# Splitting the attention output straight from PSUM on ScalarE and VectorE instead of through an SBUF copy on GpSimd

## The edit

The full-precision SBUF copy `a_full` of the attention output is gone. ScalarE's two activations (64 partitions, 256 columns each) now read `ps_av` and write the high half directly; two subtractions of the same shape on VectorE read `ps_av` again and write the low half. GpSimd's cast and subtraction (128 partitions, 256 columns each) are gone. TensorE's next product into `ps_av`, and the output projection, now wait for VectorE's subtraction; before, the next product waited for ScalarE's copy. In VectorE's turn the new work stands behind the remainder of the transposed probabilities and ahead of the late projection remainders.

```diff
@@ -257,7 +257,6 @@
         ptl = [sb(f"probT_l{i}", [P, 2, HEADS, P], F32R) for i in range(2)]
         ah = [sb(f"attnT_h{i}", [P, KC, GRP * P], F32R) for i in range(2)]
         al = [sb(f"attnT_l{i}", [P, KC, GRP * P], F32R) for i in range(2)]
-        a_full = sb("attnT_full", [P, KC, P])
         oT = shared.oT[:].rearrange("p (k t) -> p k t", k=KC)
 
         ps_s = ps("ps_scores", [P, 2, 2, 2 * P])
@@ -294,17 +293,16 @@
         w_high, w_low = signal("w_high", range(4)), signal("w_low", range(4))
         xT_high = signal("xT_high", kinds["x"])
         qk_low, v_low = signal("qk_low", kinds["qk"]), signal("v_low", kinds["v"])
-        top_made, bias_made, recip_made, pt_low = (
-            signal(n, turns) for n in ("top_made", "bias_made", "recip_made", "pt_low"))
+        top_made, bias_made, recip_made, pt_low, av_low = (
+            signal(n, turns) for n in ("top_made", "bias_made", "recip_made", "pt_low", "av_low"))
 
         xT_full = signal("xT_full", kinds["x"])
         qk_high, v_high = signal("qk_high", kinds["qk"]), signal("v_high", kinds["v"])
-        exp_made, pt_high, av_full = (signal(n, turns) for n in ("exp_made", "pt_high", "av_full"))
+        exp_made, pt_high, av_high = (signal(n, turns) for n in ("exp_made", "pt_high", "av_high"))
         out_full, w1_high, w2T_high = signal("out_full", kinds["o"]), signal("w1_high", range(4)), signal("w2T_high", range(2))
 
         half_set, rstd_made = signal("half_set", [0]), signal("rstd_made", groups)
         xT_low, prob_made = signal("xT_low", kinds["x"]), signal("prob_made", turns)
-        av_high, av_low = signal("av_high", turns), signal("av_low", turns)
 
 
         w1_turns, w2T_turns = (NBLK - 11, NBLK - 10, NBLK - 7, NBLK - 6), (NBLK, NBLK + 1)
@@ -420,7 +418,7 @@
                 G = group(g)
                 pe.wait_ge(*v_low.at(0 if G == MEM else G, 1))
                 pe.wait_ge(*pt_low.at(g))
-                pe.wait_ge(*av_full.at(g - 1))
+                pe.wait_ge(*av_low.at(g - 1))
                 for c2 in range(KC):
                     vc = slice(c2 * P, (c2 + 1) * P)
                     i = matmul_split(e, ps_av[:, c2], [(vh[par][:, at + kb, vc], vl[par][:, at + kb, vc]) for kb in range(2)],
@@ -497,13 +495,14 @@
                                      scale=1.0 / DH ** 0.5, accum_out=sm[:, 2, h:h + 1])
                 i.then_inc(*exp_made(g))
 
-            def copy_av(g):
+            def round_av(g):
+                G, cols = group(g), rows_in_group(g)
                 act.wait_ge(*av_done.at(g))
-                act.wait_ge(*av_low.at(g - 1))
+                act.wait_ge(*out_done.at(before(G), KC - 1))
                 for half in range(2):
                     r = slice(half * DH, (half + 1) * DH)
-                    i = e.activation(a_full[r], ps_av[r, :, half * P:(half + 1) * P], ACTF.Copy)
-                i.then_inc(*av_full(g))
+                    i = e.activation(ah[slot(G)][r, :, cols], ps_av[r, :, half * P:(half + 1) * P], ACTF.Copy)
+                i.then_inc(*av_high(g))
 
             def round_w1(n):
                 k, cols = n // 2, slice((n % 2) * (HID // 2), (n % 2 + 1) * (HID // 2))
@@ -529,7 +528,7 @@
                 if a in turns:
                     soft(a)
                 if a - 3 in turns:
-                    copy_av(a - 3)
+                    round_av(a - 3)
                 for kind, *key in late + output_at(a):
                     do[kind](*key)
                 if a in w1_turns:
@@ -617,6 +616,15 @@
             def rest_pt(g):
                 dve.wait_ge(*pt_high.at(g))
                 e.tensor_tensor(ptl[g % 2][:], ps_pt[:], pth[g % 2][:], ALU.subtract).then_inc(*pt_low(g))
+
+            def rest_av(g):
+                G, cols = group(g), rows_in_group(g)
+                dve.wait_ge(*av_high.at(g))
+                for half in range(2):
+                    r = slice(half * DH, (half + 1) * DH)
+                    i = e.tensor_tensor(al[slot(G)][r, :, cols], ps_av[r, :, half * P:(half + 1) * P],
+                                        ah[slot(G)][r, :, cols], ALU.subtract)
+                i.then_inc(*av_low(g))
 
             def rest_w2T(k):
                 dve.wait_ge(*w2T_high.at(k))
@@ -648,6 +656,8 @@
                     do[kind](*key)
                 if a - 2 in turns:
                     rest_pt(a - 2)
+                if a - 3 in turns:
+                    rest_av(a - 3)
                 for kind, *key in late:
                     do[kind](*key)
                 if 0 <= a and G < NGRP and j == 0:
@@ -678,15 +688,6 @@
                 p, sm = pr[g % NPR], small[g % NPR]
                 pool.wait_ge(*recip_made.at(g))
                 e.tensor_tensor(p[:], p[:], sm[:, 3].unsqueeze(2).broadcast_to([P, HEADS, 2 * P]), ALU.mult).then_inc(*prob_made(g))
-
-            def halve_av(g):
-                G, cols = group(g), rows_in_group(g)
-                pool.wait_ge(*av_full.at(g))
-                pool.wait_ge(*out_done.at(before(G), KC - 1))
-                e.tensor_copy(ah[slot(G)][:, :, cols], a_full[:]).then_inc(*av_high(g))
-                pool.wait_ge(*av_high.at(g))
-                e.tensor_tensor(al[slot(G)][:, :, cols], a_full[:], ah[slot(G)][:, :, cols],
-                                ALU.subtract).then_inc(*av_low(g))
 
             def rest_w1(n):
                 k, cols = n // 2, slice((n % 2) * (HID // 2), (n % 2 + 1) * (HID // 2))
@@ -711,8 +712,6 @@
                         rest_x(*key)
                 if 0 <= a and a % GRP == 0 and a // GRP + 3 < NGRP:
                     root(a // GRP + 3)
-                if a - 3 in turns:
-                    halve_av(a - 3)
                 if a - 1 in w1_turns:
                     rest_w1(w1_turns.index(a - 1))
```

## The program it belongs to

```python
x = x + attn(layernorm(x), ...)      # attention, a memory MLP with one gradient step, a gated merge
x = x + ffn(layernorm(x), ...)       # mixture of 8 experts, top 2

def _swa(x_in, wq, wk, wv, wo):      # x_in: 8 sequences of 64 memory rows + 1024 tokens, 256 wide, 4 heads
    ...
    mask = (j <= i) & (j > i - WINDOW)             # WINDOW = 128
    logits = jnp.einsum('bhqd,bhkd->bhqk', q, k) / np.sqrt(dh).astype(np.float32)
    attn = jax.nn.softmax(jnp.where(mask, logits, NEG), axis=-1)
    out = jnp.einsum('bhqk,bhkd->bhqd', attn, v)
    return out.transpose(0, 2, 1, 3).reshape(B, S, D) @ wo.T
```

## Baseline

| | before |
|---|---|
| median of 3 | 2547.04 us (2547.02 to 2547.8) |
| profiled execution | 2547.02 us, span 2545.2 us |
| PE busy over the span | 2428.3 us, 95% |
| DVE / ACT / POOL busy over the span | 1764.3 (69%) / 1286.1 (51%) / 1415.2 us (56%) |
| busy from 191 to 255 us, inside attention (64 us) | PE 60.73, DVE 49.00, ACT 48.46, POOL 39.68 us |
| granted TensorE clock in that stretch | 1.00 |

### Its profile

One profiled execution on the slowest core, in us unless ns is written; L12 is line 12 of the kernel. 1 busy time (PEld: TensorE's weight loads), 2 busy tenths in 40 slices (PEclk: granted clock), 3 DMA queues, 4 the chain that ended last, 5 costly groups with the idle time before them and its releaser, 6 DMA issues. The chain is left out here.

```text
span 2545.2 us, 41152 instructions
## 1 busy us (share of the span) xinstructions
PE 2428.3 (95%) x15649; PEld 2160.6 (85%) x15649; DVE 1764.3 (69%) x3705; ACT 1286.1 (51%) x2259; POOL 1415.2 (56%) x940
## 2 busy tenths in 40 slices
PE   6999999899999999999999979999999969999998
PEld 5888888688889998888889967777777769999998
DVE  5777776577677766767676666766666656777765
ACT  3777778644444444444444335656556523444333
POOL 2556566656666666666666624666666543433333
PEclk8999999999999999999999989999999979999999
DMA  3122221520000000101000032223222134444441
GB/s 121 61 90 78 76 76 58 211 94 28 26 26 26 26 26 26 34 26 30 26 26 21 28 110 77 95 96 98 77 78 71 37 126 133 134 144 129 156 137 56
DMA packets 135285, 190.34 MB, mean 75 GB/s; under 512 B 13426, under 2 KB 103959, under 8 KB 134960
## 3 DMA queue, kind: packets, MB, share of 16 engines
q1 hardware_dynamic: 121264, 157.27, 19.2%
q0 software_dynamic: 13824, 30.44, 3.6%
HBM read 123.13 MB, written 72.12 MB: 77 GB/s over the span
## 5 line engine op out<-in xcount | busy, mean ns | idle before, releaser
L2113 POOL TENSOR_TENSOR m_hl<-m_hf,m_hh 128x512 fp32r<-128x512 f32 x112 | 168.8, 1518 | 146.2 <-ACT m_hh L1776 146.2
L2474 POOL DMA_INDIRECT out<-e_ys,slot_token x80 | 83.0, 1038 | 233.4 <-DVE e_ys L2430 223.2
L680 POOL TENSOR_TENSOR prob<-prob,softmax_small 128x1024 f32<-128x1024 f32 x65 | 124.4, 1914 | 117.8 <-DVE softmax_small L615 117.8
L104 PE MATMUL e_ps_y<-r_w_h,e_hl 128*128 128x256 f32 x640 | 181.1, 283 | 0.0
L104 PE MATMUL e_ps_y<-r_w_l,e_hh 128*128 128x256 f32 x640 | 179.0, 280 | 0.0
L104 PE MATMUL e_ps_y<-r_w_h,e_hh 128*128 128x256 f32 x640 | 178.9, 280 | 0.0
L823 POOL DMA_INDIRECT xbuf_d<-xn,scatter_rows x128 | 151.3, 1182 | 46.5 <-issue 38.1
L2363 ACT ACTIVATE e_hf<-e_ps_z,e_b 128x640 f32<-128x640 f32 x128 | 101.8, 795 | 148.0 <-PE e_ps_z L104 147.6
L104 PE MATMUL e_ps_z<-slotsT_h,w_l 128*128 128x320 f32 x512 | 159.5, 312 | 1.1 <-DVE slotsT_l L2408 1.1
L104 PE MATMUL e_ps_z<-slotsT_l,w_h 128*128 128x320 f32 x512 | 159.3, 311 | 0.0
L104 PE MATMUL e_ps_z<-slotsT_h,w_h 128*128 128x320 f32 x512 | 159.3, 311 | 0.0
(11 more groups left out here) (306 smaller groups left out, 9078.3 us busy)
## 6 DMA issues: line engine op xcount, KB each, us to landing
shared_x<-in_x SPq DMA_DIRECT2D x32, 512.0 KB, 4.9
shared_xT<-xT_d SPq DMA_DIRECT2D x64, 256.0 KB, 4.7
new_w1T<-in_W SPq DMA_DIRECT2D x16, 1024.0 KB
new_w2T<-in_W SPq DMA_DIRECT2D x16, 1024.0 KB, 5.9
xbuf_d<-new_w1T SPq DMA_DIRECT2D x16, 650.0 KB, 8.0
slots<-xbuf_d SPq DMA_DIRECT2D x15, 650.0 KB, 7.1
xn_d<-xn SPq DMA_DIRECT2D x32, 256.0 KB, 2.5
xT_d<-shared_xT SPq DMA_DIRECT2D x32, 256.0 KB, 2.6
```

What stands on the lines that cost most here:

```text
L104: i = e.matmul(out, a, b, start=first and not onto and n == 0, stop=last and n == len(terms) - 1, skip_group_check=onto)
L680: e.tensor_tensor(p[:], p[:], sm[:, 3].unsqueeze(2).broadcast_to([P, HEADS, 2 * P]), ALU.mult).then_inc(*prob_made(g))
L2113: e.tensor_tensor(hl[:, t, 0:N], hf[(HC * C + t) % NZ][:, 0:N], hh[:, t, 0:N], ALU.subtract).then_inc(*h_low(C, t))
L2474: e.indirect_dma_start(io["out"], bass.IndirectOffsetOnAxis(ap=token[i % 2][:, b:b + 1], axis=0), ys[:, b], None, bounds_check=NT - 1, oob ...
```

## A guess before measuring

TensorE was taken to set the pace while attention runs. 7 us of added waiting over 14 groups, less 2.5 us of gains, gave +4.5 us: 2551.5 us, range 2543 to 2559.

## Measured

The edit cost 0.8% of the run time.

| | before | changed |
|---|---|---|
| median | 2547.03 us | 2568.98 us |
| lowest to highest (4 runs each) | 2545.49 to 2547.8 us | 2565.03 to 2570.8 us |
| VectorE busy, 191 to 255 us | 49.00 us | 56.15 us |
| ScalarE busy, 191 to 255 us | 48.46 us | 47.41 us |
| GpSimd busy, 191 to 255 us | 39.68 us | 28.51 us |

The changed kernel takes 1.008 times as long, 95% interval 1.0067 to 1.0092. The medians of the four runs are 22 us apart; over all 17 timed executions of the changed kernel the median is 2566.92 us, and the ratio of 1.008 stands for some 20 us.

What follows compares the result with a forecast made beforehand.

Steps and rivals of the forecast that it cites:

- GpSimd's load does not set when its chain starts: Input split, once per group: GpSimd starts after VectorE's reciprocal, so taking 0.40 and 0.7 us operations off it brings nothing forward.
- the pair's price: VectorE, in front of the value remainder: the two half-width subtractions from PSUM were estimated at 0.8 us together.
- VectorE's lateness in the groups: Four-block groups: remainder 0.2 us late, growing over three turns to 0.5 us at the reciprocal, lengthening TensorE's input-split wait.
- VectorE's later work, pushed by over 1 us: Later in the same turn on VectorE: this delay was claimed to meet no TensorE wait.
- the gain at the end of the phase: Mostly near the end of attention, and at the last output projection: 2.5 us taken off the time.
- the last output projection loses a step: Last output projection, waiting 2.12 us behind copy, round and subtraction: one step fewer, 0.5 us gained.
- the wait for probabilities: TensorE's 5 waits for scaled probabilities, 2.6 us, mostly near the end where GpSimd is back to back: about 2 us goes.
- the groups' term: TensorE's wait for the input split: 14 groups times 0.5 us, 7 us lost.

## Afterwards

### Why the prediction was wrong

The change moved the low half of the attention output to VectorE, and the kernel went from 2547.03 to 2568.98 us. Forecast were 2551.5 us, within 2543 to 2559. Over more executions of the changed kernel the median is 2566.92 us, 1.008 times the kernel before, so the loss is 20 to 22 us.

**Main cause.** The attention phase runs in turns, one per block of 128 tokens, four to a group. The pair of subtractions lengthened a serial ring between two engines of which neither is full (VectorE 56.15, ScalarE 47.41 us busy in 64 us), and at the end of the phase it closed one that had been open. ScalarE does the exponentials and, behind them, the attention output's high half; VectorE does the pair, which needs that half, and only then its other work and the next block's maxima; the next exponentials need those maxima. With the pair the ring is 6.61 us, up from 6.34 us, where TensorE's turn is 6.18 us, and 5.36 us at the end of the phase where the turns had been 3.9 to 4.9 us. Twelve groups lose 11.3 us and the last twelve turns 8.4 us, 6.6 us of it in the seven turns of 5.36 us. What shows it as the cause: with VectorE's normalisation moved ahead of the pair, the same instructions took 2553.24 us, turns of 6.61 us shrank to 5.96 us and a group from 27.66 to 26.60 us (26.58 us with the same move in the kernel before), while the end of the phase kept its 5.36 us; and in the kernel before, a dummy of 1.53 us put at the pair's place, holding nothing of TensorE's, gave turns of 7.29 us, 6.05 us at the end of the phase, and 2610.49 us.

**Right: GpSimd's load does not set when its chain starts.** The forecast said that freeing GpSimd of its 0.40 and 0.7 us operations would not bring forward its splitting of the normalised input into halves, which TensorE waits for once a group. That wait was 14.9 us before and 16.0 us after, and GpSimd just idled longer for VectorE's reciprocal (4.07 in place of 1.80 us in one such turn).

**Right: the pair's price.** Forecast 0.8 us, measured 0.86 us.

**Right in kind, too small and in another wait: VectorE's lateness in the groups.** The forecast followed a delay of 0.2 us that the softmax inherits, to an estimated 0.5 us a group, 7 us over 14 groups (the trace has 13 such waits, which makes 6.5 us), and put it into TensorE's wait for the input split. Measured were 0.99 us a group, 11.3 us over twelve. That wait grew by 1.1 us in all; the loss lies in one that the forecast did not have, for the value remainder, the low half of the value projection, whose PSUM bank TensorE needs for its next transposes: 10.6 us, up from 0.8 us, 0.70 us of it in one group of the steady part. It comes earlier in the group and so takes up most of the lateness before the other wait is reached. The forecast had parts of the ring in hand, even that VectorE's 1.64 us idle came from ScalarE, but it estimated how the delay grows instead of closing the circle and comparing it with TensorE's turn. Closed, the kernel before already turns in 6.34 us against TensorE's 6.18 us. With the ring shortened by moving the normalisation, the kernel before falls to 2543.47 us (0.9984 times its own time, 0.9974 to 0.9993), which speaks for a small price of the ring before the change. That VectorE's later work, pushed by over 1 us, meets no TensorE wait was right: in a steady group TensorE's only waits over 0.1 us are the two named.

**Wrong: the gain at the end of the phase.** This is the step that failed. The forecast took off 2.5 us, since GpSimd, back to back there, would be relieved and the last output projection loses a step. The last projection did gain, 2.12 to 1.75 us of wait. But the last twelve turns went from 52.9 to 61.3 us, 8.4 us lost where 2.5 us were to be gained. In the kernel before nothing that VectorE did in those turns waited for ScalarE's attention copy, so its maxima ran ahead of it; the pair made that tie, and the turn became 1.98 + 0.79 + 0.88 + 1.71 = 5.36 us. Relieving GpSimd did not show, as the wait for probabilities, which was to lose about 2 us, rose from 2.6 to 4.3 us. This error of sign, 11 us, is more than half of the miss of 17.5 us; the groups' term is another 4 us of it.

**Not the main cause: the longer hold of the attention tile.** With TensorE's wait moved from ScalarE's copy to GpSimd's later cast, the kernel before took 2549.07 us (ratio 1.0007, 0.9997 to 1.0017). It lost 1.3 us, all in the last three turns of the phase, where the changed kernel loses 1.8 us; that much of the loss may be the hold. Nor is it VectorE's load alone: with only ScalarE's rounding moved ahead of its exponentials, the changed kernel took 2550.67 us with the same work on every engine.

The Trainium skill (Perfetto Trace Analysis, Optimization Strategy) says to find the gaps on the engine that is being optimised and to determine what semaphore ends them. Here that leads to the value remainder on VectorE: TensorE's wait for it grew from 0.8 to 10.6 us. By the Trainium skill (Perfetto Trace Analysis, Identifying the Most-Contended Engine) that engine is the one with the highest occupancy, where TensorE is judged by its arithmetic rate or by the share of time that its weight loads take. In the kernel before this points at TensorE, whose weight loads filled 52.24 and whose products 60.73 of the 64 us; what the change moved was a ring of two engines at 77% and 76% in that stretch.

### What to carry to other kernels

Before work is put on an engine because it idles there, write down the ring through it: follow the next turn's first operation back, across engines, to this turn's first, add the starts' distances, and compare the sum with the turn of the engine that sets the pace. An operation that needs another engine's last product of the turn, and stands ahead of this engine's first product of the next, lengthens the ring by its duration, less the wait that it fills, however idle both engines are. Do it for every stretch of the phase, the end above all: a ring that the steady turns nearly hide is bare where the turns are short, and the cure may be only an order, as independent work moved into the wait (the normalisation here) brought the changed kernel from 1.008 to 1.0026 times the kernel before, some 14 of 20 us.

### What the runs showed of the hardware

A VectorE subtraction with two SBUF inputs, 32 partitions by 144 columns, mostly took 0.30 us, and 1.23 us (300.61 to 301.84) where GpSimd's 128x512 subtractions ran beside it, until 301.68 us; three in a row took 1.53 us beside GpSimd's cast, which itself took 0.53 in place of 0.40 us. The pair of the change, which reads one input from PSUM, took 0.85 or 0.86 us in all 65 blocks. This agrees with the Trainium skill (SBUF — State Buffer, SBUF: two separate sides), by which a VectorE operation with two SBUF inputs and a GpSimd operation that reads SBUF take turns at a shared pair of ports for whole instructions.

The start of the first block's attention copy, ahead of which the change affects nothing, differed by 3.5 us between the two profiled runs (71.02 and 67.53 us). In the run of before TensorE was granted 0.83 and 0.84 of full speed from 30 to 40 us and from 60 to 70 us, so partly 1.2 GHz; in the changed kernel's run 1.00, all 2.4 GHz. In the 10 us ahead of the later stretch TensorE was busy 6.16 us before and 6.82 us in the changed kernel's run, at a granted 0.67 and 0.75, so these figures alone do not say why only the one went on at the lower level. Differences between two profiles of a few us are to be located before they are explained.
